# Column results of a bidirectional scan: two transposing adds per chunk, or a contiguous merge and one transposing add

## Chip, cores and metric

The kernel runs on one core of one Trainium2 chip. The metric is the device time of one execution in microseconds; of several executions the median is taken.

## What is computed

The input x has 8 images of 96 x 96 tokens with 256 channels. A layer norm over the channels is followed by a projection to 512 channels, which splits into x_in and a gate. x_in goes through a 3 x 3 depthwise convolution and a silu, which gives u. Then comes the part that the change touches:

```
seq_row = u.reshape(B, L, Dm)
seq_col = u.transpose(0, 2, 1, 3).reshape(B, L, Dm)
...
yf = _ssm_scan(s, ...)                        # forward over the 9216 tokens
yb = flip(_ssm_scan(flip(s, axis=1), ...))    # backward
...
y = 0.5 * (y_row + y_col)                     # y_col transposed back first
y = y * sigmoid(gate)
out = x0 + y @ w_out + b_out
```

So for every channel four scans are summed: forward and backward over the tokens in row order, forward and backward in column order. All values are float32.

## The kernel before

The work is cut into 16 units, one for each image and half of the channels (128 channels lie on the 128 partitions). A unit has 12 steps. In one step the engines do a twelfth of four different jobs that belong to different units or images: the x side (layer norm, transpose and projection of a job of 384 tokens, `x`), the convolution with silu for the next unit (`conv`), the scans of this unit (`scan`) and the gate side with the output projection for an earlier image (`gate`). The loop `run_periods` gives each period n the parts that exist there: periods 0 and 1 have no gate side, 2 to 11 have everything, 12 has the x side in all but its last steps, 13 and 14 have no x side, 15 has no convolution, 16 and 17 have the gate side alone. Units 0 to 15 are the periods with scans. Each engine runs its own instruction stream; they are tied together by semaphores, and an instruction waits in order, with all that stands behind it on its engine.

On VectorE the sequence is written out by hand in `step` (lines 994 to 1024). A unit's scans are 24 pairs, two in each step. A pair is one forward scan (line 880) and one backward scan (line 899), each over a chunk of 768 tokens. Pairs 0 to 11 of phase 0 scan `slot`, which holds u in row order, and pairs 0 to 11 of phase 1 scan `u_col`, a copy of it in column order that ScalarE makes in steps 0 to 2 (line 666). The forward scan goes through the chunks upwards, the backward scan downwards. In the first half of a phase (c below HALF = 6) both write to the buffer `hs`; in the second half they overwrite their own source. So after a phase each chunk has one result in `hs` and the other in the source.

The steps 0 to 5 are phase 0, the steps 6 to 11 phase 1. Between the scans stand, in each step of a full unit and in this order: pair 2s, the residual of the output (line 944), the adds of pair 2s, pair 2s + 1, the gate (line 951, its output is `sg`), the statistics of the layer norm (lines 857, 862), the adds of pair 2s + 1. `pair_adds` (line 976) waits for the two scans of its pair c and then calls `add` for the chunks c - 1 and 12 - c:

- in steps 0 to 2 (q = 0) it folds u, scaled, into `hs` (line 910);
- in steps 3 to 5 (q = 1) it adds `hs` to `slot`, both contiguous (line 913);
- in steps 6 to 8 and for pair 6 (q = 2) it adds a chunk of `hs` to `slot`, and for pairs 7 to 12 (q = 3) a chunk of `u_col`. Both stand on line 919. The source is in column order and `slot` in row order, so that one operand is read across: 8 columns of 96 rows.

Pair "12" stands for the two adds at the end of the unit (lines 1034, 1035). Behind them a memset (line 1037) raises `s_ready`. SyncE waits for it to store the sums in `slot`, and ScalarE to overwrite `u_col` for the next unit.

The other engines in one step of a full unit: TensorE does the output projection (lines 528, 530), the transposes of the gate side and of the x side (line 491), a half of the convolution (line 518), the gate projection (line 497), the other half of the convolution and the projection of x (line 497). ScalarE does, among others, the tanh of the gate (line 672), the layer norm of the gate side `xn_g` (line 591) and the evacuation `xs` (line 688). The queue of SyncE has in each step: the store of `xs` of the step before (line 308), four loads of `cb` (line 383), the load of `sg` (line 422), a load of `xa` (line 325), one of the scan's ratios `tab` (line 433), one of `xg` (line 330), in the first steps a store of `slot` (line 376), and a second load of `tab`. A load of `tab` waits for the backward scan that used its half of the buffer; `xg` waits for the residual. The gate on VectorE waits for the tanh and for the load of `sg`, and the output projection waits for the gate.

Of the kernel before, what the change touches and what calls it, by code (L numbers as in the profile page):

```python
# [28 lines left out]
ALU = mybir.AluOpType  # L29
# [23 lines left out]
def finished(g):  # L53

    return g + 2
# [43 lines left out]
def conv_seq_kernel(nc, x, ln_g, ln_b, w_in, b_in, conv_w, conv_b, a_logit, ssm_b, ssm_c, ssm_d,  # L99
# [35 lines left out]
    with ctx:  # L135
# [6 lines left out]
        def sem(name):  # L142
            return ctx.enter_context(nc.semaphore(name))
# [91 lines left out]
        state_saved = sem("state_saved")  # L235
        d_added = sem("d_added")
        rows_added = sem("rows_added")
        cols_added = sem("cols_added")
        s_ready = sem("s_ready")
        s_stored = [sem(f"s_stored{r}") for r in range(PIECES)]  # L240
# [506 lines left out]
        def _(dve):  # L747
# [154 lines left out]
            def add(n, par, q, c):  # L902


                u = slotf[par]
                lo = c * CH
                uv, hv = u[:, lo:lo + CH], hs[:, lo:lo + CH]
                if q == 0:

                    dve.scalar_tensor_tensor(out=hv, in0=uv, scalar=del_c[:, par:par + 1], in1=hv,  # L910
                                             op0=ALU.mult, op1=ALU.add).then_inc(d_added, 1)
                elif q == 1:
                    dve.tensor_tensor(uv, uv, hv, ALU.add).then_inc(rows_added, 1)
                else:

                    src = hs[:, lo:lo + CH].rearrange("p (w h) -> p h w", h=HH) if q == 2 else \
                        u_col[:, c * CR:(c + 1) * CR, :].rearrange("p w h -> p h w")
                    dst = slot[par][:, 0:HH, c * CR:(c + 1) * CR]
                    dve.tensor_tensor(dst, dst, src, ALU.add).then_inc(cols_added, 1)  # L919

            def settle_states(n):

# [8 lines left out]
            def period(n, par, x=False, conv=False, scan=False, gate=False):  # L931
# [22 lines left out]
                def pair_scans(s, k):  # L954
# [12 lines left out]
                    if c == 0 and q == 2:  # L967
                        dve.wait_ge(scan_f, before(n * (2 * PER_UNIT) + PER_UNIT))
                        dve.wait_ge(scan_b, n * (2 * PER_UNIT) + (PER_UNIT + 2))
                        add(n, par, 1, PER_UNIT - 1)  # L970
                        add(n, par, 1, 0)
                        dve.wait_ge(rows_added, (n + 1) * PER_UNIT)
                    forward(n, src, phase, c)
                    backward(n, src, phase, c)

                def pair_adds(s, k, scans=(0, 1)):

                    q = s // STEPS
                    phase, c = q // 2, HALF * (q % 2) + 2 * (s % STEPS) + k
                    if c == 0 or (c == HALF and q == 1):  # L980
                        return

                    qq = 2 if (q == 3 and c == HALF) else q
                    if q == 3 and c == HALF + 1:
                        dve.wait_ge(cols_added, n * (2 * PER_UNIT) + PER_UNIT)
                    pr = n * (2 * PER_UNIT) + (PER_UNIT * phase + c)
                    if 0 in scans:
                        dve.wait_ge(scan_f, finished(pr))
                        add(n, par, qq, c - 1)
                    if 1 in scans:  # L990
                        dve.wait_ge(scan_b, pr + 3)
                        add(n, par, qq, PER_UNIT - c)

                def step(s, e):
                    gx, gg = x_job(n, s), g_job(n, s)
# [33 lines left out]
                if final_g:  # L1029
                    add_residual(JOBS - 1, 1, PER_UNIT - 1)  # L1030
                if scan:
                    dve.wait_ge(scan_f, before(n * (2 * PER_UNIT) + 2 * PER_UNIT))
                    dve.wait_ge(scan_b, n * (2 * PER_UNIT) + (2 * PER_UNIT + 2))
                    add(n, par, 3, PER_UNIT - 1)
                    add(n, par, 3, 0)
                    dve.wait_ge(cols_added, (n + 1) * (2 * PER_UNIT))
                    dve.memset(state[:, :], 0.0).then_inc(s_ready, 1)  # L1037
                if static and n == UNITS - 1:
                    add_residual(g_job(n, PER_UNIT - 1), 1)
# [33 lines left out]
```

## Time and profile before

| | |
|---|---|
| runs | 3533.04, 3542.64, 3544.96 us; median 3542.64 |
| profiled execution | 3518.0 us, span 3516.2 us |
| mean granted clock of TensorE | 0.94 of full speed |
| busy: TensorE, VectorE, ScalarE, GpSimd | 82%, 81%, 54%, 38% |
| line 919, transposing adds | 384, in two groups of 192, 280.7 and 280.6 us |

The span goes from the first to the last instruction. Busy time is the time in which an engine had an instruction under way. In a row of a timeline stand the start in us from the span's start, the length in us, engine, line, operation, output and inputs, the number of instructions merged into the row, and in brackets the idle time before it with what ended it. Records of consecutive instructions of VectorE overlap a little, so that the distance from start to start is shorter than a record.

### The profile page before, as it was taken

How to read it: one execution, taken by the hardware profiler on the slowest of the kernel's cores; microseconds unless marked ns; L12 is line 12 of the kernel's file. 1: busy time of each engine (PE TensorE's matmuls, PEld its weight loads, DVE VectorE, ACT ScalarE, POOL GpSimd, SP SyncE). 2: the span in 40 equal slices, each digit the busy share in tenths (PEclk: the TensorE clock that was granted, in tenths of full speed). 3: DMA queues.
4: the chain of work that ended last, by engine and by line, in shares of the span. 5: the costliest groups of instructions: out<-in, count | busy, mean ns of one | idle time of the engine just before them, and what ended most of it. 6: DMA issues, size and time to landing. Idle time of an engine off the chain costs nothing.

```text
span 3516.2 us, 55971 instructions
## 1 busy us (share of the span) xinstructions
PE 2869.0 (82%) x17480; PEld 1596.4 (45%) x17480; DVE 2860.2 (81%) x3200; ACT 1895.0 (54%) x3138; POOL 1336.4 (38%) x1157
## 2 busy tenths in 40 slices
PE   4697675999989998999899998999998878655555
PEld 2443232555554554455455554555554444343434
DVE  4417999899999998998989898999999999992111
ACT  4666354657575756565565656575756353422222
POOL 3323646363645455453627363555443000000000
PEclk8899888999999999999999999999999999987877
DMA  6677696889888887888787878888888888544333
GB/s 234 239 210 197 173 254 186 264 231 283 233 265 238 266 237 241 255 246 257 229 260 227 282 222 254 240 271 239 256 256 247 231 227 226 195 147 162 115 116 110
DMA packets 585819, 792.80 MB, mean 225 GB/s; under 512 B 43232, under 2 KB 519904, under 8 KB 585568
## 3 DMA queue, kind: packets, MB, share of 16 engines
q1 hardware_dynamic: 477088, 690.83, 67.2%
q10 hardware_dynamic: 108480, 99.11, 8.2%
q8 instruction: 98, 1.61, 0.2%
q14 instruction: 153, 1.25, 0.1%
HBM read 540.49 MB, written 249.30 MB: 225 GB/s over the span
## 4 chain that ended last, share of the span: by engine, by line
issue 39%; POOL 27%; DVE 15%; DMA 8%; PE 5%; ACT 3%; SPq 2%; ACTq 0%; POOLq 0%; DVEq 0%
POOL ln_x L729 8%; DMA xg<-in_x_dram 7%; POOL lt L724 6%; POOL ln_x L731 5%; DVE slot L919 5%; POOL lt L725 4%; PE ps_o L530 3%; POOL ln_gt L739 2%; DVE u_col L880 2%; POOL ln_ring L734 2%; DVE hs L880 1%; DVE hs L899 1%; DVE u_col L899 1%; ACT xn_g L591 1%; PE ps_g L491 1%
## 5 line engine op out<-in xcount | busy, mean ns | idle before, releaser
L518 PE MATMUL ps_c<-cb,wc 128*32 128x380 f32 (+1 forms) x9216 | 834.9, 498 | 2.1 <-ACT slot L611 0.9
L724 POOL TENSOR_SCALAR lt<-mv 128x3 f32<-128x3 f32 x192 | 287.5, 1498 | 1303.3 <-DVE mv L862 1298.8
L530 PE MATMUL ps_o<-w_out_sb,sg 128*128 128x256 f32 x2304 | 637.5, 411 | 0.0
L497 PE MATMUL ps_x<-xt_x,w_in_sb 128*128 128x384 f32 x1536 | 572.1, 518 | 59.1 <-ACT xt_x L646 59.1
L591 ACT ACTIVATE xn_g<-xg,ln_gt 128x256 f32<-128x256 f32 x576 | 304.3, 593 | 536.5 <-DMA xg<-in_x_dram 531.9
L497 PE MATMUL ps_g<-xt_g,w_in_sb 128*128 128x384 f32 x1536 | 544.4, 497 | 17.5 <-ACT xt_g L637 17.5
L530 PEld LDWEIGHTS ps_o<-w_out_sb,sg 128*128 128x128 f32 x2304 | 436.7, 211 | 104.3 <-issue 24.4
L518 PEld LDWEIGHTS ps_c<-cb,wc 128*32 128x32 f32 x9216 | 266.2, 111 | 450.8 <-issue 435.1
L497 PEld LDWEIGHTS ps_x<-xt_x,w_in_sb 128*128 128x128 f32 x1536 | 286.8, 197 | 332.8 <-issue 123.2
L739 POOL COPY ln_gt<-ln_ring 128x6 f32<-128x6 f32 x192 | 129.7, 675 | 784.1 <-ACT xn_g L591 783.9
L591 ACT ACTIVATE xa<-xa,ln_x 128x256 f32<-128x256 f32 x576 | 304.3, 600 | 214.7 <-POOL ln_ring L734 214.6
L637 ACT ACTIVATE xt_g<-ps_g,cols 128x384 f32<-128x384 f32 x384 | 236.9, 667 | 327.0 <-PE ps_g L491 325.5
L497 PEld LDWEIGHTS ps_g<-xt_g,w_in_sb 128*128 128x128 f32 x1536 | 277.9, 189 | 271.2 <-issue 93.0
L672 ACT ACTIVATE ps_g<-ps_g,more 128x384 f32<-128x384 f32 x384 | 198.0, 555 | 372.0 <-PE ps_g L497 372.0
L951 DVE SCALAR_TENSOR_TENSOR sg<-ps_g,sg 128x768 f32<-128x768 f32 x192 | 182.5, 950 | 259.7 <-ACT ps_g L672 187.9
L491 PE MATMUL ps_g<-ident,xn_g 128*128 128x128 f32 x1152 | 177.9, 295 | 237.1 <-DVE sg L951 140.3
L729 POOL TENSOR_TENSOR ln_x<-lt,mhalf 128x3 f32<-128x3 f32 x192 | 348.5, 1815 | 16.0
L528 PE MATMUL ps_o<-bo,ones 128*128 128x256 bf16 x576 | 170.5, 296 | 205.9 <-DVE sg L951 203.9
L857 DVE BATCH_NORM_STATS2 bst<-xa 128x6 f32<-128x256 f32 x576 | 206.4, 415 | 140.7 <-DMA xa<-in_x_dram 138.7
L919 DVE TENSOR_TENSOR slot<-slot,hs 128x768 f32<-128x768 f32 x192 | 280.7, 1507 | 0.0
L919 DVE TENSOR_TENSOR slot<-slot,u_col 128x768 f32<-128x768 f32 x192 | 280.6, 1516 | 0.0
L666 ACT ACTIVATE u_col<-slot 128x3072 f32<-128x3072 f32 x48 | 271.0, 5647 | 11.0 <-DVE state L1037 10.8
(80 smaller groups left out, 3816.8 us busy)
## 6 DMA issues: line engine op xcount, KB each, us to landing
tab<-ratio_scratch SPq DMA_DIRECT2D x386, 384.0 KB, 5.3
cb<-xin_scratch SPq DMA_DIRECT2D x768, 192.0 KB, 4.3
xa<-in_x_dram SPq DMA_DIRECT2D x216, 384.0 KB, 5.4
scan_scratch<-slot SPq DMA_DIRECT2D x96, 768.0 KB, 7.6
xg<-in_x_dram SPq DMA_DIRECT2D x192, 384.0 KB, 6.1
sg<-scan_scratch SPq DMA_DIRECT2D x192, 384.0 KB, 4.9
out_dram<-xo ACTq DMA_DIRECT2D x192, 384.0 KB, 4.9
xin_scratch<-xs SPq DMA_DIRECT2D x132, 384.0 KB, 3.4
```

What stands on the lines that cost most here:

```text
L491: ins = pe.transpose(ps_t[:, k, t * P:(t + 1) * P], src[:, t, k * P:(k + 1) * P], ident[:, :])
L497: ins = pe.matmul(ps_t[:, j, 0:JOB], w_in_sb[:, k, first + j * P:first + (j + 1) * P], src[:, k, :], start=(k == 0), stop=(k == KH - 1))
L518: ins = pe.matmul(acc[b][WIDE * g:WIDE * (g + 1), :, lo:hi], wc[:, j, g, dw + 1, b, :], cb[e][:, g, :, lo + dw:hi + dw], start=(dw == 0), ...
L530: ins = pe.matmul(o, sg[:, k, t * P:(t + 1) * P], w_out_sb[:, k, :], start=False, stop=(k == KH - 1))
L591: ins = act.activation(dst[:, t, :], src[:, t, :], ACT.Identity, bias=numbers[:, TILES + t:TILES + t + 1], scale=numbers[:, t:t + 1])
L637: ins = act.activation(xt_g[:, k, :], ps_g[:, k, 0:JOB], ACT.Identity, bias=b_c[:, k:k + 1], scale=g_c[:, k:k + 1])
L666: act.activation(u_col[:, :, R * s:R * (s + 1)].rearrange("p w h -> p h w"), slot[par][:, R * s:R * (s + 1), :], ACT.Copy).then_inc(ucol_r ...
L724: pool.tensor_scalar(lt[:, 0, :], mv[:, :, 1], 1.0, LN_EPS, ALU.mult, ALU.add).then_inc(ln_step, 1)
L729: pool.tensor_tensor(ln_x[e][:, 0:TILES], lt[:, 0, :], mhalf[:, :], ALU.pow).then_inc(ln_step, 1)
L739: pool.tensor_copy(ln_gt[:, :], ln_ring[:, g % RING, :]).then_inc(ln_copied, 1)
L857: ins = dve.bn_stats(bst[:, t, :], xa[e][:, t, :])
L919: dve.tensor_tensor(dst, dst, src, ALU.add).then_inc(cols_added, 1)
```

## The change

Line numbers in the diff are those of the file before. `add` keeps its parts for q = 0 and q = 1. The transposing part becomes two functions: `merge_cols` adds a chunk of `hs` to the same chunk of `u_col`, both contiguous, and `add_cols` adds that chunk of `u_col` across into `slot`. Both are called by `cols_adds(c)`, which runs behind the pairs 7 to 11 of phase 1 and, as c = 12, at the unit's end. Behind the pairs 0 to 6 of phase 1 nothing is added any more. Per unit there are 12 merges and 12 transposing adds in the place of 24 transposing adds. A semaphore `cols_merged` orders each add behind its merge, and a wait is put ahead of pair 6 of phase 1, since the adds that stood between pair 5 and pair 6 are gone.

```diff
@@ -235,6 +235,7 @@
         state_saved = sem("state_saved")
         d_added = sem("d_added")
         rows_added = sem("rows_added")
+        cols_merged = sem("cols_merged")
         cols_added = sem("cols_added")
         s_ready = sem("s_ready")
         s_stored = [sem(f"s_stored{r}") for r in range(PIECES)]
@@ -909,14 +910,20 @@
 
                     dve.scalar_tensor_tensor(out=hv, in0=uv, scalar=del_c[:, par:par + 1], in1=hv,
                                              op0=ALU.mult, op1=ALU.add).then_inc(d_added, 1)
-                elif q == 1:
+                else:
                     dve.tensor_tensor(uv, uv, hv, ALU.add).then_inc(rows_added, 1)
-                else:
-
-                    src = hs[:, lo:lo + CH].rearrange("p (w h) -> p h w", h=HH) if q == 2 else \
-                        u_col[:, c * CR:(c + 1) * CR, :].rearrange("p w h -> p h w")
-                    dst = slot[par][:, 0:HH, c * CR:(c + 1) * CR]
-                    dve.tensor_tensor(dst, dst, src, ALU.add).then_inc(cols_added, 1)
+
+            def merge_cols(c):
+
+                lo = c * CH
+                dve.tensor_tensor(ucf[:, lo:lo + CH], ucf[:, lo:lo + CH], hs[:, lo:lo + CH], ALU.add
+                                  ).then_inc(cols_merged, 1)
+
+            def add_cols(par, c):
+
+                dst = slot[par][:, 0:HH, c * CR:(c + 1) * CR]
+                dve.tensor_tensor(dst, dst, u_col[:, c * CR:(c + 1) * CR, :].rearrange("p w h -> p h w"), ALU.add
+                                  ).then_inc(cols_added, 1)
 
             def settle_states(n):
 
@@ -970,26 +977,36 @@
                         add(n, par, 1, PER_UNIT - 1)
                         add(n, par, 1, 0)
                         dve.wait_ge(rows_added, (n + 1) * PER_UNIT)
+                    if c == HALF and phase == 1:
+                        dve.wait_ge(scan_b, n * (2 * PER_UNIT) + (PER_UNIT + HALF + 2))
                     forward(n, src, phase, c)
                     backward(n, src, phase, c)
 
-                def pair_adds(s, k, scans=(0, 1)):
+                def cols_adds(c):
+
+                    pr = n * (2 * PER_UNIT) + (PER_UNIT + c)
+                    last = c == PER_UNIT
+                    dve.wait_ge(scan_f, before(pr) if last else finished(pr))
+                    merge_cols(c - 1)
+                    dve.wait_ge(scan_b, pr + (2 if last else 3))
+                    merge_cols(PER_UNIT - c)
+                    for i, chunk in enumerate((c - 1, PER_UNIT - c)):
+                        dve.wait_ge(cols_merged, n * PER_UNIT + (2 * (c - HALF) - 1 + i))
+                        add_cols(par, chunk)
+
+                def pair_adds(s, k):
 
                     q = s // STEPS
                     phase, c = q // 2, HALF * (q % 2) + 2 * (s % STEPS) + k
-                    if c == 0 or (c == HALF and q == 1):
+                    if phase == 1 and c > HALF:
+                        cols_adds(c)
+                    if phase == 1 or c == 0 or c == HALF:
                         return
-
-                    qq = 2 if (q == 3 and c == HALF) else q
-                    if q == 3 and c == HALF + 1:
-                        dve.wait_ge(cols_added, n * (2 * PER_UNIT) + PER_UNIT)
-                    pr = n * (2 * PER_UNIT) + (PER_UNIT * phase + c)
-                    if 0 in scans:
-                        dve.wait_ge(scan_f, finished(pr))
-                        add(n, par, qq, c - 1)
-                    if 1 in scans:
-                        dve.wait_ge(scan_b, pr + 3)
-                        add(n, par, qq, PER_UNIT - c)
+                    pr = n * (2 * PER_UNIT) + c
+                    dve.wait_ge(scan_f, finished(pr))
+                    add(n, par, q, c - 1)
+                    dve.wait_ge(scan_b, pr + 3)
+                    add(n, par, q, PER_UNIT - c)
 
                 def step(s, e):
                     gx, gg = x_job(n, s), g_job(n, s)
@@ -1029,11 +1046,8 @@
                 if final_g:
                     add_residual(JOBS - 1, 1, PER_UNIT - 1)
                 if scan:
-                    dve.wait_ge(scan_f, before(n * (2 * PER_UNIT) + 2 * PER_UNIT))
-                    dve.wait_ge(scan_b, n * (2 * PER_UNIT) + (2 * PER_UNIT + 2))
-                    add(n, par, 3, PER_UNIT - 1)
-                    add(n, par, 3, 0)
-                    dve.wait_ge(cols_added, (n + 1) * (2 * PER_UNIT))
+                    cols_adds(PER_UNIT)
+                    dve.wait_ge(cols_added, (n + 1) * PER_UNIT)
                     dve.memset(state[:, :], 0.0).then_inc(s_ready, 1)
                 if static and n == UNITS - 1:
                     add_residual(g_job(n, PER_UNIT - 1), 1)
```

## Rows read from the trace of the kernel before

**Rows 1.** The page, busy time by engine and two groups of VectorE.

```profile
PE 2869.0 (82%) x17480; PEld 1596.4 (45%) x17480; DVE 2860.2 (81%) x3200; ACT 1895.0 (54%) x3138; POOL 1336.4 (38%) x1157
...
L919 DVE TENSOR_TENSOR slot<-slot,hs 128x768 f32<-128x768 f32 x192 | 280.7, 1507 | 0.0
L919 DVE TENSOR_TENSOR slot<-slot,u_col 128x768 f32<-128x768 f32 x192 | 280.6, 1516 | 0.0
```

**Rows 2.** Windows of units 2 to 12, sums: first, middle, last stretch.

```profile
sum 1124.90, PE 1026.09 PEld 555.82 DVE 984.20 ACT 764.78 POOL 361.83; mean PE 93.28 PEld 50.53 DVE 89.47 ACT 69.53 POOL 32.89
...
sum 528.00, PE 492.71 PEld 268.14 DVE 516.21 ACT 275.33 POOL 381.83; mean PE 44.79 PEld 24.38 DVE 46.93 ACT 25.03 POOL 34.71
...
sum 433.20, PE 383.13 PEld 222.85 DVE 427.93 ACT 242.29 POOL 306.06; mean PE 34.83 PEld 20.26 DVE 38.90 ACT 22.03 POOL 27.82
```

**Rows 3.** Timeline of VectorE, unit 8, gate of step 9 to the unit's end.

```profile
1892.90 0.94 DVE L951 SCALAR_TENSOR_TENSOR sg<-ps_g,sg 128x768 f32<-128x768 f32 x1
...
1908.62 0.93 DVE L951 SCALAR_TENSOR_TENSOR sg<-ps_g,sg 128x768 f32<-128x768 f32 x1
...
1910.92 2.94 DVE L919 TENSOR_TENSOR slot<-slot,u_col 128x768 f32<-128x768 f32 x2
1913.77 1.81 DVE L880 TENSOR_TENSOR_SCAN u_col<-tab,u_col 128x768 f32<-128x768 f32 x1
...
1924.35 0.92 DVE L951 SCALAR_TENSOR_TENSOR sg<-ps_g,sg 128x768 f32<-128x768 f32 x1
...
1926.64 5.85 DVE L919 TENSOR_TENSOR slot<-slot,u_col 128x768 f32<-128x768 f32 x4
```

**Rows 4.** Timeline of VectorE, the row adds of unit 8.

```profile
1816.18 1.79 DVE L913 TENSOR_TENSOR slot<-slot,hs 128x768 f32<-128x768 f32 x2
1817.89 1.81 DVE L880 TENSOR_TENSOR_SCAN slot<-tab,slot 128x768 f32<-128x768 f32 x1
```

**Rows 5.** Waits of VectorE: who waited for whom, us in total, times, longest.

```profile
DVE hs L880 <- DVE slot L913: 1.7, 8, 0.2
```

**Rows 6.** Timeline of TensorE, steps 8 and 9 of unit 8.

```profile
1877.88 0.28 PE L528 MATMUL ps_o<-bo,ones 128*128 128x256 bf16 x1
...
1889.16 2.85 PE L497 MATMUL ps_x<-xt_x,w_in_sb 128*128 128x384 f32 x8
1893.90 0.28 PE L528 MATMUL ps_o<-bo,ones 128*128 128x256 bf16 x1 [1.89 <-DVE sg L951]
```

**Rows 7.** Timeline of SyncE's queue, steps 6 and 7 of unit 8.

```profile
1852.20 0.57 SPq L308 DMA_DIRECT2D xin_scratch<-xs  x1
...
1857.68 0.37 SPq L330 DMA_DIRECT2D xg<-in_x_dram  x1
...
1867.35 0.59 SPq L308 DMA_DIRECT2D xin_scratch<-xs  x1
```

**Rows 8.** Timeline of ScalarE, steps 7 to 9 of unit 8.

```profile
1864.62 1.58 ACT L591 ACTIVATE xn_g<-xg,ln_gt 128x256 f32<-128x256 f32 x3 [3.85 <-DMA xg<-in_x_dram]
...
1887.21 1.03 ACT L672 ACTIVATE ps_g<-ps_g,more 128x384 f32<-128x384 f32 x2 [2.63 <-PE ps_g L497]
```

**Rows 9.** Timeline of all engines, two steps of unit 14.

```profile
2937.64 0.28 PE L528 MATMUL ps_o<-bo,ones 128*128 128x256 bf16 x1 [1.40 <-DVE sg L951]
...
2940.58 0.82 PE L491 MATMUL ps_g<-ident,xn_g 128*128 128x128 f32 x6
...
2946.27 1.03 ACT L672 ACTIVATE ps_g<-ps_g,more 128x384 f32<-128x384 f32 x2 [3.13 <-PE ps_g L497]
...
2951.91 0.28 PE L528 MATMUL ps_o<-bo,ones 128*128 128x256 bf16 x1 [3.62 <-DVE sg L951]
...
2953.58 1.91 PE L530 MATMUL ps_o<-w_out_sb,sg 128*128 128x256 f32 x4
...
2956.52 0.82 PE L491 MATMUL ps_g<-ident,xn_g 128*128 128x128 f32 x6
```

**Rows 10.** Window of unit 1: length, busy us of each engine, granted clock, DMA.

```profile
446.00:600.80 154.80, 96.72 (x685) 43.08 (x685) 152.89 (x171) 73.23 (x111) 87.10 (x58) 0.83 0.79 214
```

## Prediction

> **What bounds the kernel now.** I read the page's first part and the groups of instructions first. VectorE is busy 81% of the span and TensorE 82%, so neither average names a bound [rows 1]. What matters is the order of work inside a unit (one channel half of one image, 12 steps, 16 units). I cut the eleven full units (numbers 2 to 12) at VectorE's gate instruction L951, of which each step has one: from the unit's start to the gate of step 6, from there to the gate of step 9, and from there to the end of the unit. I call these the first stretch, the middle stretch and the last stretch.
>
> In the last stretch VectorE is busy 427.9 of 433.2 us, and the rest is the start-up between instructions: no other engine is waited for there. In the middle stretch it is busy 516.2 of 528.0 us, so it waits a little. In the first stretch it is busy 984.2 of 1124.9 us: there it waits for others for a good tenth of the time [rows 2]. Per unit these stretches last 102.3, 48.0 and 39.4 us.
>
> **Where the transposing adds stand.** In the last stretch the timeline of VectorE shows, between the gate of step 10 and that of step 11 (15.73 us), four adds L919 from u_col in two pairs, each pair 2.85 us from its start to the next instruction; after the last gate four more stand in a row, 5.85 us [rows 3]. The middle stretch has 12 adds L919, those of the pairs 1 to 6, all of them from hs. The last stretch has 12, of the pairs 7 to 12, all from u_col.
>
> **What the change does to VectorE.** The 12 adds from hs leave the middle stretch. Those from u_col cost 2.85 / 2 = 1.42 us in a pair and 5.85 / 4 = 1.46 in the row of four [rows 3], and the two kinds of L919 have the same mean record, 1507 and 1516 ns [rows 1]; I take 1.45, so 12 x 1.45 = 17.4 us of work leave each unit. In their place come 12 contiguous adds into u_col, and all of them come in the last stretch, two behind each of the pairs 7 to 12. The nearest row is the row add L913, which has the same size, type and layout of its operands: two of them take 1.71 us from the start of the first to the start of the next instruction, 0.86 each [rows 4]. So 12 x 0.86 = 10.4 us of work come to the last stretch, and the 12 adds that were there stay. VectorE's work falls by 7.0 us in each unit, 112 us in 16.
>
> The new waits: each merge waits for a scan that stands ahead of it on VectorE, as the adds did; each add waits for a merge with another instruction between or behind it. I cost them at nothing; the row adds wait in the same way and start 0.86 us apart. The other end is the bubble of 1.7 / 8 = 0.2 us that a scan shows when it waits for the row add right ahead of it [rows 5]; 12 of them, 2.4 us per unit, are kept for the range. The added wait ahead of pair 6 is for a scan that ended before the gate and the statistics, which stand between: nothing. The dropped wait on cols_added gave nothing back either. No transfer is added or moved. The loads of tab are released by the scans, which come sooner in the middle stretch; a load that is late there is covered by the chain below.
>
> **The last stretch.** VectorE was the bound there, with nothing to hide behind. The memset that releases the next unit stands at its end, and ScalarE's copy of the slot and SyncE's stores wait for it. So the whole 10.4 us lie on the path: +10.4.
>
> **The middle stretch.** Here the question is what is late next. Three rows tell it. First, TensorE: from the start of one output projection to the end of the last projection of x in the same step, 1877.88 to 1892.01, it works without a gap for 14.1 us, and only then waits 1.89 us for VectorE's gate [rows 6]. So a step can't be shorter than 14.1 us, and three of them 42.3. Second, the loop through SyncE: the store of xs at 1852.20 is followed by the load of xg at 1857.68 (behind cb, sg, xa and tab in the same queue); ScalarE takes it up at 1864.62, having waited 3.85 us for this transfer, and then evacuates xs, which releases the next store at 1867.35. That is 15.15 us for one turn, in which no instruction of VectorE ends a wait [rows 7, 8]. Third, in the trace as it is, ScalarE's tanh of step 9 is done at 1887.21 + 1.03 = 1888.24, while VectorE gets to the gate at 1892.90: it was 4.6 us late after three steps [rows 3, 8]. With its 5.8 us of adds per step gone, VectorE has 15.7 - 5.8 = 9.9 us of work in a step and waits for that chain instead.
>
> The gain of the middle stretch is bounded by 48.0 - 42.3 = 5.7 us (TensorE alone) and 48.0 - 3 x 15.15 = 2.5 us (the loop alone). I take 4.2, a little under the 4.6 that the unit in the trace shows, because the second load of tab will be issued sooner and so shares the DMA engines with xg. **Net of a full unit: 10.4 - 4.2 = +6.2 us; eleven of them, +68 us.**
>
> **The other five units.** Units 13 and 14 have no x side. There TensorE starts an output projection at 2937.64, the tanh behind it begins at 2946.27 and ends at 2947.30, and the gate with its handover adds about 1.2: 10.9 us against the 14.3 after which VectorE lets the next projection start [rows 9]. The middle stretch gains 3 x 3.4 = 10.2 and the last loses 10.4: +0.2 each. Unit 15 has no convolution either; I take 10.0 us per step: 3 x 4.3 = 12.9 against 10.4, -2.5. Units 0 and 1 have no gate side, and VectorE fills 152.9 of 154.8 us of unit 1 [rows 10], 12.9 us per step on average; a middle step with 5.8 us of transposing adds, where others have 3.4 us of row adds or less, is about 13.9 and keeps 8.1 of work. The two ends are 8.1 and 13.9; nearer to the first, I take 9.5, for the loads of tab come a scan pair (3.5 us) and a transfer (some 5) apart: 3 x 4.4 = 13.2 against 10.4, -2.8 each. Together 0.4 - 2.5 - 5.6 = -7.7, say -7 us. The steps after the last unit, which have the gate side alone, don't change.
>
> **The sum:** +68 - 7 = +61 us on the profiled execution's 3518, 3579, or +1.73%. The median of the three runs is 3542.64, 0.7% above this execution; the same ratio gives 3604.
>
> **The clock of TensorE.** In the last stretch TensorE now waits 1.89 us in a step for the gate [rows 6], and will wait 1.9 + 3.5 = 5.4. After an idle 3.62 us the trace shows the output projection at the lower of the clock's two levels (1.2 and 2.4 GHz): it took 4.6 us, 2951.91 to 2956.52, where the one before took 2.9, 2937.64 to 2940.58. That is 1.7 us more; the transposes that follow take 0.82 us in both, the upper level [rows 9]. Those 1.7 us lie inside the 5.4 us of waiting, so I cost them at nothing. The Trainium skill ("TensorE: Matmul & The Clock Gate", Part 1: The HAM clock gate) says that the array's clock is halved when it has been idle and comes back only after it has been busy again. By that rule a longer wait in every step could cost more than this one row shows; it is rival 4 below.
>
> **The rivals.**
> 1. *VectorE's work decides everywhere* (faster). If nothing else were near, a step of the middle stretch would fall to 9.9 us and the kernel would lose 16 x 7.0 = 112 us: 3518 - 112 = 3406, on the median 3430. For it: VectorE hardly waits in the middle stretch. Against it: TensorE's 14.1 us without a gap. It decides only if TensorE's part of a step is under some 12.5 us, where 3 steps give back the 10.4. Chance 0.07.
> 2. *The delay is taken up by the next unit's idle time* (same). VectorE waits (1124.9 - 984.2) / 11 = 12.8 us in the first stretch, more than the 6.2. If the chain of the others could run ahead during the last stretch, nothing would be left: 3518 to 3528, on the median about 3545. Against it: the gate, the residual and the load of xg are handed over job by job, so the others can't be more than a step ahead. Chance 0.06.
> 3. *The middle stretch gives nothing* (slower still). If the loop is held by the DMA engines at 16 us, 11 x 10.4 - 7 = 107 us stay, 3625, on the median 3650. For it: in the first stretch, where VectorE has less to do, a step is some 102.3 / 6.5 = 15.7 us all the same. Against it: stores of the slot go out there, not in the middle stretch. Chance 0.09.
> 4. *The clock stays low in the last stretch* (much slower): a step of 14.1 us at half the clock is 28, against VectorE's 19.2, 8.8 us more in two steps of eleven units: 3579 + 194 = 3773. Against it is the quick return in [rows 9]. Chance 0.03.
> That the change doesn't do what it says can be left out: the counts follow from the code.
>
> **How the numbers follow.** The forecast has the remaining 0.75. Its own range is a net of 4.7 to 10.3 per full unit (gains of 5.7 and 2.5, the latter with the bubbles): 11 x 4.7 - 7 = +45 and 11 x 10.3 - 7 = +106, with the run's scatter of 6 us. The range 3570 to 3650 holds that and number 3. A difference under 0.3% (11 us) can't be told from no change here. Faster 0.08, same 0.07, slower 0.85.
>
> **What would show it.** Right: L919 x192 instead of x384 and a new group x192 of about 0.9 us; VectorE's busy time about 105 to 112 us lower and the span longer; middle stretches near 43.8 us with VectorE waiting for ScalarE's tanh or for sg, last stretches near 49.8 us without waits, two steps of 19.2 us in each; TensorE waiting some 5 us for the gate there. Wrong: middle stretches under 38 us (number 1), first stretches shorter by 6 us (number 2), middle stretches still at 48 us (number 3), a granted clock well under 1.00 in the last stretches with VectorE waiting there (number 4). A merge of 1.5 us would make the last stretch 8 us longer still.

## The result and the profile after

The changed kernel takes 3605.93 us (median of 4 runs, 3602.46 to 3609.17) against 3541.86 before (4 runs): ratio 1.018, 95% interval 1.0157 to 1.0203. It is slower by 64 us.

The page and the groups of VectorE's instructions, busy time and mean record in ns:

```profile
PE 2917.8 (81%) x17480; PEld 1628.1 (45%) x17480; DVE 2762.5 (77%) x3200; ACT 1890.6 (52%) x3138; POOL 1056.5 (29%) x1157
...
L925 DVE TENSOR_TENSOR slot<-slot,u_col 128x768 f32<-128x768 f32 x192 | 281.6, 1511 | 0.0
```

```profile
L919 DVE TENSOR_TENSOR u_col<-u_col,hs 128x768 f32<-128x768 f32 x192 | 173.9, 948 | 0.0
```

VectorE is busy 98 us less than before, and idle in 23% of a longer span. The 384 transposing adds have become 192 with the same record, and the 192 merges have a record of 948 ns. The same three stretches as in [rows 2], cut at the gate instruction (now L958), summed over the units 2 to 12:

```profile
sum 1128.80, PE 1015.75 PEld 552.10 DVE 984.75 ACT 756.73 POOL 337.00; mean PE 92.34 PEld 50.19 DVE 89.52 ACT 68.79 POOL 30.64
...
sum 500.10, PE 469.69 PEld 257.88 DVE 334.13 ACT 276.07 POOL 234.50; mean PE 42.70 PEld 23.44 DVE 30.38 ACT 25.10 POOL 21.32
...
sum 552.40, PE 468.81 PEld 268.01 DVE 543.24 ACT 243.43 POOL 223.59; mean PE 42.62 PEld 24.36 DVE 49.39 ACT 22.13 POOL 20.33
```

The first stretches are as they were (1124.9 to 1128.8 us). The middle ones fell from 528.0 to 500.1, 2.5 us per unit, while VectorE's busy time in them fell by 182 us: it now stands idle for a third of them. The last ones rose from 433.2 to 552.4, 10.8 us per unit, and VectorE fills them as before. The full units together are 95 us longer. Where that comes from is seen in VectorE's timeline of unit 8, from the gate of step 10 to the end of the unit:

```profile
1951.74 0.94 DVE L958 SCALAR_TENSOR_TENSOR sg<-ps_g,sg 128x768 f32<-128x768 f32 x1
...
1954.05 1.79 DVE L919 TENSOR_TENSOR u_col<-u_col,hs 128x768 f32<-128x768 f32 x2
1955.76 2.92 DVE L925 TENSOR_TENSOR slot<-slot,u_col 128x768 f32<-128x768 f32 x2
1958.61 1.80 DVE L881 TENSOR_TENSOR_SCAN u_col<-tab,u_col 128x768 f32<-128x768 f32 x1
...
1962.91 1.81 DVE L919 TENSOR_TENSOR u_col<-u_col,hs 128x768 f32<-128x768 f32 x2
1964.64 2.96 DVE L925 TENSOR_TENSOR slot<-slot,u_col 128x768 f32<-128x768 f32 x2
...
1970.95 0.95 DVE L958 SCALAR_TENSOR_TENSOR sg<-ps_g,sg 128x768 f32<-128x768 f32 x1
...
1973.27 1.79 DVE L919 TENSOR_TENSOR u_col<-u_col,hs 128x768 f32<-128x768 f32 x2
1974.98 2.88 DVE L925 TENSOR_TENSOR slot<-slot,u_col 128x768 f32<-128x768 f32 x2
1977.79 1.82 DVE L919 TENSOR_TENSOR u_col<-u_col,hs 128x768 f32<-128x768 f32 x2
1979.53 2.97 DVE L925 TENSOR_TENSOR slot<-slot,u_col 128x768 f32<-128x768 f32 x2
1982.57 0.06 DVE L1051 MEMSET state<- 128x2 f32 x1
```

Two merges take 1.71 us from the start of the first to the next instruction, as the row adds of [rows 4] do, and a step that took 15.73 us takes 1970.95 - 1951.74 = 19.21. Between the two gates VectorE waits for no other engine and no load (its only gap is 0.15 us between the two statistics instructions); the dependences on `cols_merged` cost nothing. The middle stretch of the same unit, waits of VectorE (us in total, times, longest) and then the queue of SyncE in one of its steps:

```profile
DVE sg L958 <- DMA sg<-scan_scratch: 11.4, 3, 5.1
DVE bst L858 <- DMA xa<-in_x_dram: 1.3, 3, 0.9
```

```profile
1893.43 0.57 SPq L309 DMA_DIRECT2D xin_scratch<-xs  x1
...
1897.01 0.40 SPq L423 DMA_DIRECT2D sg<-scan_scratch  x1
...
1898.90 0.37 SPq L331 DMA_DIRECT2D xg<-in_x_dram  x1
1899.46 0.40 SPq L434 DMA_DIRECT2D tab<-ratio_scratch  x1
1908.99 0.59 SPq L309 DMA_DIRECT2D xin_scratch<-xs  x1
```

VectorE waits for the load of `sg`, which stands in the same queue behind the store of `xs`, as `xg` does. A turn from store to store takes 15.56 us; `xg` is issued 5.47 us into it, as in [rows 7]. But the second load of `tab` is issued 0.56 us behind `xg` now; in the turn of [rows 7] it came 3.54 us behind:

```profile
1861.22 0.35 SPq L433 DMA_DIRECT2D tab<-ratio_scratch  x1
```

Over the whole kernel the median from issue to landing rose from 5.3 to 5.8 us for `tab` and from 6.1 to 6.5 for `xg`.

TensorE in the last stretch of unit 8:

```profile
1952.73 0.28 PE L529 MATMUL ps_o<-bo,ones 128*128 128x256 bf16 x1 [3.96 <-DVE sg L958]
...
1955.67 1.85 PE L531 MATMUL ps_o<-w_out_sb,sg 128*128 128x256 f32 x4
1957.35 0.82 PE L492 MATMUL ps_g<-ident,xn_g 128*128 128x128 f32 x6
...
1971.95 0.39 PE L529 MATMUL ps_o<-bo,ones 128*128 128x256 bf16 x1 [3.45 <-DVE sg L958]
...
1977.68 0.88 PE L492 MATMUL ps_g<-ident,xn_g 128*128 128x128 f32 x6
```

In step 10 it waited 3.96 us for the gate and ran most of the projection at the lower level of its clock (the last four matmuls 1.85 us, the whole 1957.35 - 1952.73 = 4.62 us, where [rows 9] have 2.9 at the upper level); the transposes were at the upper level. In step 11 it waited 3.45 us and the projection took 5.73. The mean granted clock of the last stretches was 0.90 to 0.97, where it had been 1.00, and VectorE never waited for TensorE there.

### The profile page after: what moved, and what is told of

Read it like the earlier page. It is cut to its first block, busy times and chain, and to the rows that moved or that the text cites. A ratio compares the mean times of both kernels' runs of the same rounds, so it can differ in the third digit from the quotient of the medians.

```text
span 3607.4 us, 55931 instructions
## 1 busy us (share of the span) xinstructions
PE 2917.8 (81%) x17480; PEld 1628.1 (45%) x17480; DVE 2762.5 (77%) x3200; ACT 1890.6 (52%) x3138; POOL 1056.5 (29%) x1157
## 4 chain that ended last, share of the span: by engine, by line
DMA 23%; issue 20%; DVE 19%; PE 13%; SPq 10%; ACT 9%; POOL 5%; ACTq 1%; DVEq 0%; POOLq 0%
DMA xg<-in_x_dram 19%; PE ps_o L531 6%; DVE slot L925 4%; SPq L384 4%; DVE u_col L919 3%; ACT xn_g L592 3%; DVE u_col L881 2%; ACT xs L689 2%; DVE sg L958 2%; DVE u_col L900 2%; PE ps_g L498 2%; POOL ln_x L730 2%; PE ps_g L492 2%; DMA out_dram<-xo 2%; PE ps_c L519 2%
## 5 line engine op out<-in xcount | busy, mean ns | idle before, releaser
L531 PE MATMUL ps_o<-w_out_sb,sg 128*128 128x256 f32 x2304 | 691.2, 437 | 0.0
L725 POOL TENSOR_SCALAR lt<-mv 128x3 f32<-128x3 f32 x192 | 171.8, 895 | 1655.0 <-DVE mv L863 1647.9
L958 DVE SCALAR_TENSOR_TENSOR sg<-ps_g,sg 128x768 f32<-128x768 f32 x192 | 182.8, 952 | 446.2 <-DMA sg<-scan_scratch 223.5
L531 PEld LDWEIGHTS ps_o<-w_out_sb,sg 128*128 128x128 f32 x2304 | 468.3, 226 | 122.0 <-issue 39.3
L529 PE MATMUL ps_o<-bo,ones 128*128 128x256 bf16 x576 | 178.6, 310 | 230.8 <-DVE sg L958 228.6
L740 POOL COPY ln_gt<-ln_ring 128x6 f32<-128x6 f32 x192 | 112.3, 585 | 799.8 <-ACT xn_g L592 799.6
L730 POOL TENSOR_TENSOR ln_x<-lt,mhalf 128x3 f32<-128x3 f32 x192 | 315.1, 1641 | 16.0
L492 PEld LDWEIGHTS ps_g<-ident,xn_g 128*128 128x128 f32 x1152 | 143.5, 153 | 327.8 <-issue 187.6
L925 DVE TENSOR_TENSOR slot<-slot,u_col 128x768 f32<-128x768 f32 x192 | 281.6, 1511 | 0.0
```

The costliest lines, as they stand in the source:

```text
L492: ins = pe.transpose(ps_t[:, k, t * P:(t + 1) * P], src[:, t, k * P:(k + 1) * P], ident[:, :])
L531: ins = pe.matmul(o, sg[:, k, t * P:(t + 1) * P], w_out_sb[:, k, :], start=False, stop=(k == KH - 1))
L730: pool.tensor_tensor(ln_x[e][:, 0:TILES], lt[:, 0, :], mhalf[:, :], ALU.pow).then_inc(ln_step, 1)
L925: dve.tensor_tensor(dst, dst, u_col[:, c * CR:(c + 1) * CR, :].rearrange("p w h -> p h w"), ALU.add).then_inc(cols_added, 1)
L958: dve.scalar_tensor_tensor(out=sg[:, :, :], in0=ps_g[:, :, 0:JOB], scalar=1.0, in1=sg[:, :, :], op0=ALU.add, op1=ALU.mult).then_inc(y_done, 1)
```

## Experiments

Each comparison has runs of the kernel before of its own, with medians of 3528.63, 3534.29 or 3525.13 us, and the ratios are against these. So kernels of different comparisons are best compared by their ratios.

**The merges taken out.** The changed kernel without its 12 merges.

```diff
                     dve.wait_ge(scan_f, ...)
-                    merge_cols(c - 1)
+                    add_cols(par, c - 1)
                     dve.wait_ge(scan_b, ...)
-                    merge_cols(PER_UNIT - c)
-                    for i, chunk in enumerate((c - 1, PER_UNIT - c)):
-                        dve.wait_ge(cols_merged, ...)
-                        add_cols(par, chunk)
+                    add_cols(par, PER_UNIT - c)
```

> The changed kernel without its 12 merges per unit and their waits; the results of hs in column order are left out of the sum. My theory (VectorE's work in the last stretch is on the path, the middle stretch is held by the chain through TensorE and the load of xg): the last stretches fall by the merges' 10.4 us each, from 50.2 to 39.8, the middle ones stay at 45.5. 16 x 10.4 = 166 us less than the changed kernel, 3440, ratio to the kernel before 0.971. Rival, VectorE's whole work decides: 12 transposing adds of 1.45 us gone in 16 units against the kernel before, 278 us less, 3264, ratio 0.92. Rival, the waits on the new semaphore and not the merges' work made the change slower: the last stretches would fall by more than 10.4 us.

Measured: 3434.26 us, ratio 0.974 (0.9716 to 0.9763). Sums of the middle and the last stretches:

```profile
sum 495.20, PE 468.71 PEld 257.48 DVE 334.40 ACT 273.96 POOL 234.39; mean PE 42.61 PEld 23.41 DVE 30.40 ACT 24.91 POOL 21.31
...
sum 436.80, PE 411.82 PEld 232.71 DVE 428.76 ACT 241.78 POOL 318.77; mean PE 37.44 PEld 21.16 DVE 38.98 ACT 21.98 POOL 28.98
```

The last stretches are 436.8 / 11 = 39.7 us, 10.5 less than in the changed kernel, and the middle ones stay at 45.0. VectorE is busy 262 us less than before the change (2597.7 us against 2860.2) and the kernel is only 94 us shorter, so the sum of VectorE's work doesn't decide.

**The same number of contiguous adds, in the middle stretch.**

```diff
+                    if phase == 1 and 1 <= c <= HALF:
...
+                        merge_rows(par, c - 1)         # slot chunk += hs chunk, not turned
...
+                        merge_rows(par, PER_UNIT - c)
```

> The changed kernel with its 12 contiguous adds per unit moved to the middle stretch, behind the pairs 1 to 6, where they add hs to slot without turning it; so the column results are summed in the wrong places. Same number and kind of instructions on VectorE as in the changed kernel. My theory: in the eleven full units a middle step has 9.9 + 3.4 = 13.3 us of work under a chain of about 15.2, so nothing of it shows and these units are as long as in no_merge; the five others, whose chain is shorter, pay some 30 us. About 3470, ratio 0.98. Rival, each microsecond of VectorE's work counts wherever it stands: as long as the changed kernel, 3606, ratio 1.018.

Measured: 3470.56 us, ratio 0.9841 (0.9823 to 0.9859). The changed kernel, with the same number and kind of instructions on VectorE, is at 1.018: some 120 us more. Middle and last stretches:

```profile
sum 501.90, PE 467.05 PEld 256.40 DVE 446.31 ACT 272.48 POOL 169.09; mean PE 42.46 PEld 23.31 DVE 40.57 ACT 24.77 POOL 15.37
...
sum 437.00, PE 410.04 PEld 232.84 DVE 428.99 ACT 240.54 POOL 302.47; mean PE 37.28 PEld 21.17 DVE 39.00 ACT 21.87 POOL 27.50
```

In the middle stretches VectorE has 112 us more to do than without these adds (446.3 against 334.4), and they are 6.7 us longer in all eleven units. By the traces the eleven full units as a whole are 19 us longer than without the adds, 12 of them in the first stretches, which hold none of the adds; at 0.86 us each these would have cost 114. The five other units are 30 us longer, as expected. (That makes 49 us; the medians are 36 apart, as one profiled execution was slower and the other faster than its median.) This is the plainest of the runs: in a full unit the same add is nearly free in the middle stretch and costs its full 0.86 us in the last.

**Every merge twice.**

```diff
                     for i, chunk in enumerate((c - 1, PER_UNIT - c)):
+                        dve.wait_ge(cols_merged, ...)
+                        merge_cols(chunk)
+                    for i, chunk in enumerate((c - 1, PER_UNIT - c)):
```

> The changed kernel with every merge done twice (hs is added to u_col two times), so 12 more contiguous adds of 0.86 us in the last stretch of each unit. My theory: nothing takes them up, 16 x 10.4 = 166 us more than the changed kernel, 3772, ratio 1.065, the last stretches at 60.6 us and the first ones as they are. Rival, the idle time of the next unit's first stretch (12.8 us per unit) takes up a delay: the first stretches get shorter and the time stays under 3700.

Measured: 3755.79 us, ratio 1.0662 (1.0639 to 1.0686). First and last stretches:

```profile
sum 1114.90, PE 976.38 PEld 535.94 DVE 984.78 ACT 756.94 POOL 329.43; mean PE 88.76 PEld 48.72 DVE 89.53 ACT 68.81 POOL 29.95
...
sum 666.90, PE 514.53 PEld 290.60 DVE 658.02 ACT 246.39 POOL 269.19; mean PE 46.78 PEld 26.42 DVE 59.82 ACT 22.40 POOL 24.47
```

The last ones are 10.4 us longer once more (60.6 each). The first ones are 1114.9 instead of 1128.8, so the next unit's idle time takes up at most 1.3 us of the 10.4.

**One pair merged.** Only the chunks of pair 6 are merged, behind pair 7; the others are added twice, as before the change.

```diff
+                    if c == HALF + 1:
+                        merge_cols(c - 1)
...
+                        return
+                    add_cols(par, c - 1)
...
+                    if phase == 1 and 1 <= c < HALF:
...
+                        add_hs(par, c - 1)             # slot += hs, turned
...
+                        add_hs(par, PER_UNIT - c)
```

> A hybrid: the hs adds behind the pairs 1 to 5 stand in the middle stretch as in the kernel before, and only the two chunks of pair 7 are merged. Of VectorE's work 2.9 us leave the middle stretch and 1.7 come to the last. My theory: the middle stretch of the kernel before is only 2.5 us above its chain, so these 2.9 us give back nearly as much as the removal of all 17.4 did: 48.0 to about 46, the last stretch 39.4 to 41.1. A net of -0.3 to -0.8 us per full unit and -1.2 in the others: 10 to 15 us less than the kernel before, ratio 0.996 to 0.998. Rival, the gain of the middle stretch grows evenly with the work removed (2.5 x 2.9 / 17.4 = 0.4): +1.3 us per unit, ratio 1.004.

Measured: 3513.54 us, ratio 0.9961 (0.9945 to 0.9976). Middle and last stretches:

```profile
sum 494.20, PE 469.79 PEld 258.13 DVE 484.22 ACT 276.92 POOL 326.19; mean PE 42.71 PEld 23.47 DVE 44.02 ACT 25.17 POOL 29.65
...
sum 454.50, PE 412.94 PEld 237.44 DVE 448.07 ACT 240.08 POOL 246.60; mean PE 37.54 PEld 21.59 DVE 40.73 ACT 21.83 POOL 22.42
```

The middle stretch falls from 48.0 to 44.9 and the last rises from 39.4 to 41.3, a net of -1.1 us per full unit. So the removal of 2.9 us of work gave back 3.1, more than the removal of all 17.4 did. I had expected about 2. The two adds that it takes away stand in the last step of the stretch, which in unit 8 takes 12.9 us from gate to gate, with 0.1 us of waiting: the other engines are ahead of VectorE by then, and one short step is not enough to use that up. In the trace before, VectorE came to the gate of step 9 on average 3.1 us after the last of the two things that the gate waits for (see the part on the middle stretch below), so nearly all of the 2.9 us could count.

**The store of `xs` issued by ScalarE.** This removes SyncE's wait from the loop; no transfer is added or left out.

```diff
-                    if x and gate:
-                        store_conv_input(sp, n, par, s)
...
                         ins.then_inc(x_out, 1)
+                        if gate:
+                            store_conv_input(act, n, par, s)
```

> The changed kernel with the store of xs issued from ScalarE's queue right behind the evacuation, not from SyncE's, so that the loads of cb, sg, xa, tab and xg no longer stand behind a wait for it. My theory: that wait closes the loop which holds the middle stretch at 45.5 and the first at 102.6 us; without it both go towards TensorE's 14.1 us per step, the middle stretch to 43, the first to about 95, the last stays at 50.2. Some 8 to 10 us per full unit, 90 to 110 us, ratio 0.985 to 0.99 against the kernel before. Rival, the transfers themselves (16 DMA engines busy for about 80% of the time) hold the load of xg wherever it is issued: the middle stretch stays at 45 and the ratio at 1.018.

Measured on the changed kernel: 3455.41 us, ratio 0.9778 (0.9749 to 0.9807). The three sums, over the same eleven units, and VectorE's wait for its gate in one middle stretch:

```profile
sum 1038.70, PE 978.52 PEld 542.56 DVE 976.90 ACT 750.74 POOL 338.15; mean PE 88.96 PEld 49.32 DVE 88.81 ACT 68.25 POOL 30.74
...
sum 447.30, PE 447.30 PEld 257.94 DVE 332.61 ACT 264.14 POOL 181.98; mean PE 40.66 PEld 23.45 DVE 30.24 ACT 24.01 POOL 16.54
...
sum 547.90, PE 466.13 PEld 265.95 DVE 542.48 ACT 261.10 POOL 229.03; mean PE 42.38 PEld 24.18 DVE 49.32 ACT 23.74 POOL 20.82
```

```profile
DVE sg L958 <- ACT ps_g L671: 5.5, 2, 2.9
```

First 94.4, middle 40.7, last 49.8. The wait for the load of `sg` is gone and VectorE waits for the tanh behind TensorE, which is busy through the whole middle stretch; in unit 8 its three steps take 12.7, 13.9 and 13.9 us. The gain is larger than the 90 to 110 us expected: (102.6 - 94.4) + (45.5 - 40.7) + (50.2 - 49.8) = 13.4 us per full unit, 147 in eleven. The middle stretch begins with a short step, since the others have got ahead, and the last three steps of the first stretch, 16.1 to 16.4 us long before, fell to 13.5 and 13.7 (unit 8), where I had counted on TensorE's 14.1.

The same edit on the kernel before:

> The kernel before with the same move of the store of xs to ScalarE's queue. My theory: the first stretches fall from 102 to about 94 us, the middle ones stay near 47.5 since VectorE has that much work there, the last stay at 39.4; 80 to 90 us less, ratio 0.975. The gap to the changed kernel with the same move is then smaller than 1.8%, as the middle stretch there gains 2 us more: about 1.2 to 1.5%. Rival, the transfers hold it: ratio 1.00.

Measured: 3444.35 us, ratio 0.9744 (0.9722 to 0.9767). First and middle stretches:

```profile
sum 1049.30, PE 1000.95 PEld 554.45 DVE 976.50 ACT 760.57 POOL 351.81; mean PE 91.00 PEld 50.40 DVE 88.77 ACT 69.14 POOL 31.98
...
sum 520.00, PE 491.68 PEld 274.00 DVE 514.35 ACT 295.43 POOL 327.92; mean PE 44.70 PEld 24.91 DVE 46.76 ACT 26.86 POOL 29.81
```

The kernel before loses half of VectorE's idle time in the first stretch (12.8 us per unit before, 6.6 now) and keeps 47.3 us in the middle one, nearly all VectorE's work. The gap between change and no change has shrunk to 11 us, since the change now gets 6.6 us back in the middle stretch instead of 2.5. It is smaller than I expected (1.2 to 1.5%). By the traces the short step at the head of the middle stretch gives 2.1 us per full unit more than I had counted on, the first stretch another 1.0 (95.4 to 94.4), and the five other units are together 18 us shorter, where the prediction had 7.

The same edit on the kernel with one merged pair:

> The hybrid with one merged pair, with the same move of the store of xs. My theory: as the kernel before with that move, less 0.5 us per unit, ratio 0.97. Rival, the transfers hold it: 0.996 as without the move.

Measured: 3410.73 us, ratio 0.9652 (0.9627 to 0.9678). Middle and last stretches:

```profile
sum 487.50, PE 468.05 PEld 263.91 DVE 482.38 ACT 281.99 POOL 353.30; mean PE 42.55 PEld 23.99 DVE 43.85 ACT 25.64 POOL 32.12
...
sum 452.60, PE 418.61 PEld 243.31 DVE 447.05 ACT 238.87 POOL 265.90; mean PE 38.06 PEld 22.12 DVE 40.64 ACT 21.72 POOL 24.17
```

It is 34 us shorter than the kernel before with the store moved, where I expected 8: against that kernel the middle stretch gives back 3.0 us (47.3 to 44.3), all of the work removed, and the last costs 1.7 (39.4 to 41.1). The first stretches are 0.9 us shorter too, and of those no instruction changed.

**Where a transposing add's time goes.**

```diff
-                dve.tensor_tensor(dst, dst, u_col[:, c * CR:(c + 1) * CR, :].rearrange("p w h -> p h w"), ALU.add
+                dve.tensor_tensor(dst, dst, ucf[:, c * CH:(c + 1) * CH].rearrange("p (h w) -> p h w", w=CR), ALU.add
```

> The changed kernel, but the 12 transposing adds per unit read their chunk of u_col in its own order, 8 values in a run as the destination is written; so the column results are added untransposed. Same sizes, same destination pattern. If the 0.6 us by which such an add is dearer than a contiguous one come from the source that is read across, an add falls from 1.46 to 0.86 us, the last stretches from 50.2 to 43.1 and the time by 16 x 7.1 = 114 us against the changed kernel, ratio 0.985. If they come from the destination's runs of 8, nothing changes: ratio 1.018.

Measured: 3489.33 us, ratio 0.9871 (0.9846 to 0.9895). The group:

```profile
L925 DVE TENSOR_TENSOR slot<-slot,u_col 128x768 f32<-128x768 f32 x192 | 174.6, 950 | 0.0
```

The record falls from 1511 to 950 ns, that of a contiguous add. All of the extra time is in the source that is read across, none in the destination's runs of 8. The column results are left untransposed here, so this is a measurement and no way to do the work.

**Two and three pairs merged, with the store on ScalarE.** The diff is against the kernel with one merged pair.

```diff
-                    if c == HALF + 1:
+                    if c <= HALF + MERGED:             # MERGED = 2, or 3
                         merge_cols(c - 1)
...
-                    if phase == 1 and 1 <= c < HALF:
+                    if phase == 1 and 1 <= c <= HALF - MERGED:
```

> The hybrid with two merged pairs (the four chunks of the pairs 5 and 6 are merged behind the pairs 7 and 8, the others added twice as in the kernel before) and the store of xs on ScalarE's queue. In this setting the chain allows a middle stretch of 40.7 us (seen in the changed kernel) and the hybrid with one pair takes 44.3, all of it VectorE's. My theory: 2.9 us more leave the middle stretch, 41.4, still above the chain, and 1.7 come to the last, 42.8; -1.2 us in each of 16 units, 19 us less than with one pair, about 3392, ratio 0.960. Rival, the chain lets go of less when VectorE is less late (as with the kernel before, where 17.4 us of work gave 2.5): 44 and 42.8, 10 us more than with one pair, 0.968.

> The same with three merged pairs. My theory: VectorE's work in the middle stretch falls to 38.5 us, under the chain's 40.7, so only 0.7 of the 2.9 us come back there while the last stretch grows by 1.7 to 44.5: +1.0 us in a full unit, -1.2 in the five others; 5 us more than with two pairs, the same within 0.3%. Rival, each pair merged gives the same 1.2 us: 3373, ratio 0.955.

Measured: 3413.43 us, ratio 0.9675 (0.9657 to 0.9694), and 3408.56 us, ratio 0.966 (0.9641 to 0.9679). Two pairs, middle and last stretches, and VectorE's gates of the steps 8 and 9:

```profile
sum 471.70, PE 451.89 PEld 256.71 DVE 453.00 ACT 266.58 POOL 314.22; mean PE 41.08 PEld 23.34 DVE 41.18 ACT 24.23 POOL 28.57
...
sum 471.30, PE 435.29 PEld 250.39 DVE 465.88 ACT 253.13 POOL 261.91; mean PE 39.57 PEld 22.76 DVE 42.35 ACT 23.01 POOL 23.81
```

```profile
1809.61 0.95 DVE L966 SCALAR_TENSOR_TENSOR sg<-ps_g,sg 128x768 f32<-128x768 f32 x1
...
1821.07 0.96 DVE L966 SCALAR_TENSOR_TENSOR sg<-ps_g,sg 128x768 f32<-128x768 f32 x1 [0.86 <-ACT ps_g L671]
```

Three pairs, middle stretches:

```profile
sum 452.00, PE 447.95 PEld 256.37 DVE 421.41 ACT 263.81 POOL 309.55; mean PE 40.72 PEld 23.31 DVE 38.31 ACT 23.98 POOL 28.14
```

With two pairs the middle stretch is 42.9 us, not 41.4, and the last 42.8 as expected. Both pairs' adds stood in the same step, whose work would take some 10 us: it falls to 11.46 and ends with a wait for the tanh. The lead of the other engines is worth one short step, and not one as short as that. So neither theory had it right; the expected -1.2 us per unit were found for the first pair alone. The third pair gives back 1.8 us in the middle stretch (41.1), where I expected 0.7, and costs as much in the last. One, two and three merged pairs are the same within their intervals. With the store moved each is more than 3% faster than the kernel before; 2.6% of that is the move alone, so the merged pair is worth about 1%.

## Why the prediction was right, and where a term was not

**The last stretch (+10.4 per full unit).** Measured +10.8. The 10.4 are the merges, shown by taking them out (-10.5) and by doubling them (+10.4); most of the other 0.4 us are waits of VectorE behind the gate of step 9, for the load of `xa` (3.4 us in the eleven units). The new semaphore waits cost nothing.

**The middle stretch (-4.2).** Measured -2.5, the lower of the two bounds given. The mechanism held: VectorE waits for the chain, and with the loop through SyncE's queue opened the stretch falls to TensorE's pace. The size was off, and the term is the 4.6 us from which I took the 4.2. They are the time between the end of the tanh and VectorE's arrival at the gate of step 9. The gate waits for the load of `sg` too, and in the trace before that came later:

```profile
1884.90 0.40 SPq L422 DMA_DIRECT2D sg<-scan_scratch  x1
...
sg<-scan_scratch SPq DMA_DIRECT2D x192, 384.0 KB, 4.9
```

With the median of 4.9 us from issue to landing the load is there at 1889.8, some 1.5 us behind the tanh, so that VectorE at 1892.90 was 3.1 us late and not 4.6. In the eleven full units of that trace it was on average 4.4 us behind the tanh and 3.1 behind the landing of `sg`. From the landing for step 6 to the landing for step 9 the loop took 45.0 us on average. So 48.0 - 45.0 = 3.0 us were to be had. In the changed kernel the same three turns took 45.5 us, which leaves the 2.5.

For the 0.5 us by which the turns are longer I had allowed 0.4, for the second load of `tab` so close behind `xg`. That these loads are the cause is not shown: from issue to landing `xg` took 7.0 us on average in these stretches instead of 6.4, but without the merges the loads stand as close (0.6 us) and the three turns took 45.0, while with the adds in the middle they stand 2.1 us apart and the turns took 45.6. The wait that ended the idle time was for `sg`, one of the two that I had named.

The other bound was none. I wrote that a step can't be shorter than TensorE's 14.1 us, three of them 42.3; with the store moved the middle stretch took 40.7 us, in steps of 12.7 and 13.9, and steps of the first stretch 13.5. The forecast did not need it, but its range did.

**The other five units (-7).** Units 13 to 15 came out as worked out: 490.3 to 488.2 us, steps of 10.7, 10.7 and 10.0 us. Unit 1 became 4.8 us shorter instead of 2.8, and the time to the end of unit 0 fell by 7: a middle step there took 8.4 to 9.0 us, nearer to VectorE's own work than the 9.5 that I took.

**The sum.** From trace to trace the span grew by 91 us, where the working had 61: the full units lost 27 us more than I had counted, the two at the start gained 6 more, and 10 us came behind the last unit. That last part has no instruction that changed; it took 339 us in the trace before, 349 in this one and 337 to 348 in the kernels of the experiments, and I take it for scatter. The ratio of the medians, 1.018, lies nearer to the forecast of 1.0173 than the two traces do (1.026), because the profiled execution before (3518) was faster than the other runs of that comparison (3533 to 3545). Later comparisons have runs of the same kernel from 3518 to 3543, so it is at the fast end of its scatter and not outside. The close hit of the median owes much to luck.

**The rivals.** That VectorE's work decides everywhere is refuted by the run without merges and the run with the adds in the middle. That the next unit takes up the delay is refuted by the doubled merges. That the middle stretch gives nothing missed by 2.5 us per unit. The clock did drop in the last stretches, as the single row had it, and came back within a step: behind the gates of steps 10 and 11 the projection took 4.8 and 4.7 us on average, instead of 2.9 and 3.4. TensorE waited 3.8 and 3.1 us for these gates, less than the 5.4 of the forecast, as the slower projection takes up a part. VectorE waited for neither, so the price stayed inside TensorE's waiting. The rule of the Trainium skill ("TensorE: Matmul & The Clock Gate", Part 1: The HAM clock gate), that an idle array's clock is halved and comes back after it has been busy, agrees with the 1.85 us beside the 3.96 us of waiting; its full price, rival 4, was not paid here.

## What to carry to other kernels

A change that makes an engine's work smaller, but moves a part of it to the stretch where that engine is the bound, can make the kernel slower. Cut the trace at an instruction that every step has, and ask of each stretch which engine fills it and what would be late next; then price what leaves one stretch and what enters another apart, not their sum. Where an instruction waits for two things, measure how late it is against the later of the two. When a stretch shows a loop of waits through an in-order queue, look whether the wait that closes it can be issued from another queue: here that was worth more than the arithmetic.

## What was unexpected of the hardware

An add of 768 float32 values per partition takes 948 ns contiguous, 950 ns when it writes runs of 8 values, and 1511 ns when one source is read at a distance of 96 values. The Trainium skill ("Advanced Engine Details and Errata", SBUF Cachelines) says that SBUF has lines of 16 bytes and that an access which goes to another line each time pays a penalty; the 1511 ns agree, and so do the 950, as a run of 8 values fills two lines.

GpSimd's busy time fell from 1336.4 to 1056.5 us, though none of its instructions changed (its spans in the profile are rough). Its first operation of a step (3 values per partition) took 1498 ns on average before and 895 after; in the trace before, one of them lasted as long as the four transposing adds at the end of unit 8, which stand in [rows 3] from 1926.64 on:

```profile
1926.81 5.75 POOL L724 TENSOR_SCALAR lt<-mv 128x3 f32<-128x3 f32 x1 [2.40 <-DVE mv L862]
```

ScalarE's layer norm of the x side waited for GpSimd 85 us in total in the middle and last stretches of the eleven full units before, and not at all there after the change; VectorE did not wait for it there, and whether ScalarE's waits cost anything no run shows. The Trainium skill ("SBUF — State Buffer", SBUF: two separate sides) says that VectorE, where it reads two operands from SBUF, and a GpSimd operation that reads SBUF take one pair of ports by turns, each for a whole instruction. The row agrees, and so does the run with the source read in its own order: the same adds at 950 instead of 1511 ns bring GpSimd's busy time down to 968.3 us. But it does not follow the number of adds alone, as it is 1194.0 without the merges; no run measured the ports by themselves.
